# One cross-attention tile less, mean rows copied by DMA, a smaller warm-up memset, a weight check one step later, another order of banks

**Trace summary.** One profiled execution on the slowest core, in us unless ns is written; L12 is line 12 of the kernel. 1 busy time (PEld: TensorE's weight loads), 2 busy tenths in 40 slices (PEclk: granted clock), 3 DMA queues, 4 the chain that ended last, 5 costly groups with the idle time before them and its releaser, 6 DMA issues.

```text
span 365.0 us, 5043 instructions
## 1 busy us (share of the span) xinstructions
PE 355.5 (97%) x1768; PEld 297.1 (81%) x1768; DVE 278.1 (76%) x562; ACT 234.2 (64%) x417; POOL 63.9 (18%) x107
## 2 busy tenths in 40 slices
PE   8999999999999999999999999999999999999993
PEld 4888898877788888788889987888888888888892
DVE  3458878799999679794967659887669949666784
ACT  2144466895569867967876248467887677785811
POOL 2302462322042010001100200000110010000033
PEclk9999999999999999999999999999999999999998
DMA  7997892269595866977494115006676775960002
GB/s 235 345 253 262 275 344 83 82 206 186 162 368 178 266 194 194 251 215 235 127 280 135 57 60 190 4 2 194 194 221 188 210 233 147 272 202 2 0 31 93
DMA packets 28047, 65.47 MB, mean 179 GB/s; under 512 B 2225, under 2 KB 3186, under 8 KB 27634
## 3 DMA queue, kind: packets, MB, share of 16 engines
q0 software_dynamic: 17632, 36.70, 37.2%
q1 hardware_dynamic: 9730, 27.86, 21.8%
q10 hardware_dynamic: 656, 0.54, 0.6%
HBM read 52.51 MB, written 8.39 MB: 167 GB/s over the span
## 4 chain that ended last, share of the span: by engine, by line
PE 90%; DVE 6%; issue 1%; ACT 1%; POOLq 0%; POOL 0%; DVEq 0%; ACTq 0%
PE ps L1424 56%; PE ps L1384 9%; PE ps L1445 8%; PE ps L1289 3%; PE ps L1248 2%; PE ps L1302 2%; PE ps L1351 2%; PE ps L1252 2%; DVE R L1043 2%; PE ps L1343 1%; PE ps L1272 1%; PE ps L1312 1%; PE ps L1315 1%; DVE stats L858 1%; PE ps L1261 1%
## 5 line engine op out<-in xcount | busy, mean ns | idle before, releaser
L1424 PE MATMUL ps<-Z_hi,a_blk 128*128 128x512 f32 x448 | 174.5, 390 | 1.3 <-issue 0.7
L1424 PE MATMUL ps<-Z_lo,a_blk 128*128 128x512 f32 x448 | 174.3, 389 | 0.0
L996 DVE TENSOR_TENSOR Z_lo<-R,Z_hi 128x512 fp32r<-128x512 f32 x128 | 80.5, 684 | 42.0 <-ACT Z_hi L648 42.0
L1424 PEld LDWEIGHTS ps<-Z_hi,a_blk 128*128 128x128 f32 x448 | 84.1, 188 | 19.8 <-issue 2.4
L1424 PEld LDWEIGHTS ps<-Z_lo,a_blk 128*128 128x128 f32 x448 | 84.1, 188 | 17.3
L648 ACT CAST Z_hi<-R 128x512 fp32r<-128x512 f32 x128 | 70.3, 621 | 4.4 <-DVE R L1043 4.4
L702 ACT ACTIVATE R<-ps,scales 128x512 f32<-128x512 f32 x48 | 30.8, 686 | 13.9 <-PE ps L1424 13.9
L516 POOL DMA_DIRECT2D a_blk<-weight_sums x16 | 14.1, 880 | 116.7 <-PE ps L1424 116.6
L1445 PE MATMUL ps<-W_out,Z_hi 128*128 128x256 f32 x128 | 30.9, 284 | 0.0
L1445 PE MATMUL ps<-W_out,Z_lo 128*128 128x256 f32 x128 | 30.8, 283 | 0.0
L1043 DVE SCALAR_TENSOR_TENSOR R<-ps,scales,R 128x512 f32<-128x512 f32 x32 | 23.6, 743 | 9.3 <-ACT R L670 9.2
(11 more groups left out here) (116 smaller groups left out, 472.4 us busy)
## 6 DMA issues: line engine op xcount, KB each, us to landing
a_blk<-weight_sums POOLq DMA_DIRECT2D x16, 1024.0 KB, 5.6
a_blk<-in_ffn_w POOLq DMA_DIRECT2D x12, 1024.0 KB, 5.7
w_orig<-in_ffn_w SPq DMA_DIRECT2D x32, 352.0 KB, 3.9
prep<-in_ffn_w POOLq DMA_DIRECT2D x8, 512.0 KB, 8.0
weight_sums<-prep SPq DMA_DIRECT2D x2, 2048.0 KB, 8.7
xt<-in_x_tok SPq DMA_DIRECT2D x4, 512.0 KB, 8.3
W<-in_ffn_w POOLq DMA_DIRECT2D x1, 2048.0 KB, 9.1
x2T_kept_rows<-x2T_all SPq DMA_DIRECT2D x4, 512.0 KB, 2.6
```

The source lines that it names most:

```text
L996: nc.vector.tensor_tensor(Z[z][1][:, k, :], raw[:, k, :], Z[z][0][:, k, :].bitcast(F32), ALU.subtract).then_inc(z_ready[z], 1)
L1424: mm = nc.tensor.matmul(ps[:, banks[m], :], a[:, k, m * P:(m + 1) * P], z[part][:, k, :], start=(FRESH[p] and k == 0 and part == 0), stop= ...
```

**Starting point.**

- time, median of three: 366.98 us
- profiled execution: 366.7 us, span 365.0 us, granted clock 0.997
- TensorE matmul busy: 355.5 us (97%)
- TensorE weight load busy: 297.1 us (81%)
- VectorE busy: 278.1 us (76%)
- ScalarE busy: 234.2 us (64%)
- GpSimd busy: 63.9 us (18%)
- chain that ended last: PE 90%, DVE 6%, issue 1%, ACT 1%

**Computes.**

```python
x = layernorm(x + linear_attention(x))       # K = 64, elu(.)+1 features, causal running sums
x = layernorm(x + cross_attention(x, ctx))   # 16 heads of 64
x = layernorm(x + ffn(x))

# cross_attention, n_q = 2048, n_kv = 1601
mask = (j_idx % n_q == i_idx)                # key j belongs to query j alone
sim  = where(mask, q @ k.T * scale, max_neg)
out  = softmax(sim) @ v                      # query i < 1601: v[i]; the others: the mean of v
return out @ Wout + bout

# ffn, D = 256, hidden 1024; each linear is (x @ w) * s
h = silu(lin(x, w1, s1)) * lin(x, w2, s2)
h = gelu(lin(h, h1, t1))
h = gelu(lin(h, h2, t2))
return lin(h, w3, s3)
```

**Change tried.** The last chunk multiplies one tile: 65 key columns and 63 columns of the mean. The mean is still written to the three tiles behind, but from that tile's rows, of which the first 65 are not the mean; two DMAs from the sync queue then copy the mean rows over those. The memset ahead of the warm-up covers one of four tiles of `sT`, and the warm-up reads that tile four times. One look of the weight check moves from step 0 to step 1 of the second hidden layer. The bank orders change, with the wait for gate product 15 moved from the first to the third tile of the first hidden step.

```diff
@@ -50,9 +50,9 @@
 CHUNKS = S // T
 MEAN_TILE = -(-SC // P)
 TT = T // P
-LAST_CTX = MEAN_TILE + 1 - (CHUNKS - 1) * TT
+LAST_CTX = MEAN_TILE - (CHUNKS - 1) * TT
 LAST_KEYS = SC - (CHUNKS - 1) * T
-assert 0 < LAST_CTX <= TT
+assert LAST_CTX == 1 and P < 2 * LAST_KEYS < 2 * P
 EPS = 1e-5
 DEN_EPS = 1e-6
 EPS_ROW = 96
@@ -66,7 +66,7 @@
 HALF = FK // 2
 LOOKS = 32
 LOOK_COLS = WCOLS // LOOKS
-LOOKS_IN_STEP = [[0, 0, 0, 1, 2, 1, 1], [2, 1, 1, 2, 1, 1, 2], [2, 1, 1, 2, 1, 1, 1], [2, 1, 1, 2, 1, 1, 0]]
+LOOKS_IN_STEP = [[0, 0, 0, 1, 2, 1, 1], [1, 2, 1, 2, 1, 1, 2], [2, 1, 1, 2, 1, 1, 1], [2, 1, 1, 2, 1, 1, 0]]
 assert LOOK_COLS * LOOKS == WCOLS
 
 
@@ -93,9 +93,9 @@
 
 
 GATE_SLOTS = 2 * FK
-GATE_PAIRS = [[0, 2, 4], [4, 6, 0]]
-X_BANKS = [[4, 5, 6, 7], [2, 3, 0, 1], [2, 3, 6, 7], [0, 1, 4, 5]]
-Y_BANKS = [[2, 3, 0, 1], [4, 5, 6, 7], [0, 1, 4, 5], [2, 3, 6, 7]]
+GATE_PAIRS = [[0, 2, 4], [6, 4, 0]]
+X_BANKS = [[6, 7, 4, 5], [2, 3, 0, 1], [2, 3, 4, 5], [0, 1, 6, 7]]
+Y_BANKS = [[2, 3, 0, 1], [6, 7, 4, 5], [0, 1, 6, 7], [2, 3, 4, 5]]
 OUT_PAIRS = TT // 2
 PARTS = [(1, 0, 4), (0, 0, 4), (3, 0, 2), (3, 2, 4), (2, 0, 1), (2, 1, 2), (2, 2, 3), (2, 3, 4)]
 ACT_PARTS = (2, 3, 4, 5)
@@ -269,7 +269,7 @@
         num_copied, x2T_copied = sem("num_copied"), sem("x2T_copied")
         x1_made, x2_made, ctx_summed = sem("x1_made"), sem("x2_made"), sem("ctx_summed")
 
-        mean_step, tail_filled = sem("mean_step"), sem("tail_filled")
+        mean_step, tail_filled, mean_filled = sem("mean_step"), sem("tail_filled"), sem("mean_filled")
         sT_made, state_step, elu_made = sem("sT_made"), sem("state_step"), sem("elu_made")
         den_step, res1_made, res2_made = sem("den_step"), sem("res1_made"), sem("res2_made")
 
@@ -393,7 +393,15 @@
                     sp.wait_ge(out_made, j + 1 - sum(a < j for a in ACT_PARTS))
                 sp.dma_start(out[n, :, t0 * D:t1 * D], fin[n % 2][:, t0:t1, :]).then_inc(stored, 16)
 
+            def fill_ub_mean():
+                sp.wait_ge(u_copied, CHUNKS)
+                to = ub[(CHUNKS - 1) % 2]
+                for r in range(0, LAST_KEYS, P - LAST_KEYS):
+                    rows = min(P - LAST_KEYS, LAST_KEYS - r)
+                    sp.dma_start(to[r:r + rows, LAST_CTX:TT, :], to[LAST_KEYS:LAST_KEYS + rows, LAST_CTX:TT, :]).then_inc(mean_filled, 16)
+
             keep_x2T(0)
+            fill_ub_mean()
             keep_x2T(1)
             keep_sums(1)
             sp.wait_ge(prep_stored[1], 16)
@@ -825,7 +833,7 @@
 
         @block.vector
         def _(dve):
-            nc.vector.memset(sT[:, :, :], 0.0).then_inc(zeros_made, 1)
+            nc.vector.memset(sT[:, 0, :], 0.0).then_inc(zeros_made, 1)
             for i in range(2):
                 nc.vector.memset(qT[i][KH:P, :], 0.0)
                 nc.vector.memset(kT[i][KH:P, :], 0.0)
@@ -908,6 +916,8 @@
             def second_residual(n):
                 dve.wait_ge(x1_made, n + 1)
                 dve.wait_ge(u_copied, n + 1)
+                if n == CHUNKS - 1:
+                    dve.wait_ge(mean_filled, 16 * 2)
                 to = x2_all[:, n, :].rearrange("p (t d) -> p t d", d=D)
                 nc.vector.tensor_tensor(to, res1[n % 2][:, :, :], ub[n % 2][:, :, :], ALU.add).then_inc(res2_made, 1)
 
@@ -1284,7 +1294,7 @@
                         pe.wait_ge(tail_filled, 1)
                     if n:
                         pe.wait_ge(u_copied, n)
-                for t in (2 * half, 2 * half + 1):
+                for t in (2 * half, 2 * half + 1) if n < CHUNKS - 1 else range(LAST_CTX):
                     for k in range(DK):
                         mm = nc.tensor.matmul(u_ps[:, t, :], ctx_chunk[n % 2][:, k, t * P:(t + 1) * P], wvo[:, k, :],
                                               start=(k == 0), stop=(k == DK - 1))
@@ -1340,7 +1350,8 @@
 
             pe.wait_ge(zeros_made, 1)
             for _ in range(WARM_UP):
-                nc.tensor.matmul(ps[:, U_B, :], sT[:, 0, :], sT[:, :, :].rearrange("p t c -> p (t c)"), start=True, stop=True)
+                nc.tensor.matmul(ps[:, U_B, :].rearrange("p (t c) -> p t c", t=TT), sT[:, 0, :],
+                                 sT[:, 0, :].unsqueeze(1).to_broadcast([P, TT, P]), start=True, stop=True)
             pe.wait_ge(got_wqkv, 16)
             qkv(0, first=True)
             for half in range(2):
@@ -1406,6 +1417,7 @@
                             pe.wait_ge(gelu_made, 4 * HALF * (layer - 1) + C12 + m + 1)
                         elif p == 0 and m == 0:
                             pe.wait_ge(x2T_copied, 4 + 2 * s)
+                        elif p == 0 and m == 2:
                             pe.wait_ge(gate_made, GATE_SLOTS * s + 15)
                         elif p == 1:
                             pe.wait_ge(seeded, HALF * layer + m + 1)
```

**After the run.** Change in run time: -0.18%.

The changed kernel takes 366.47 us (median of 22 runs), the kernel before 367.04 us in as many runs beside it: a ratio of 0.9982, with a 95% interval of 0.9975 to 0.999. That is 0.57 us less where 2.0 us less were forecast, and 366.47 us lies above the range of 364.2 to 366.3 us. Medians here are over all runs; the ratios and intervals leave out the slow ones, more than 1.5% above the fastest run of their kernel, of which there were two, 371.36 us in the first experiment and 926.39 us in the fourth.

What follows compares the result with a forecast made beforehand. TensorE, busy for 97% of the span, was taken to bound the kernel. The terms 0.33 + 0.3 + 0.61 + 0.1 + 0.66 = 2.0 us off 366.98 gave 365.0 us, range 364.2 to 366.3.

Steps and rivals of the forecast that it cites:

- The weight check: Second hidden layer: with one look a step later, seeds are copied in time and TensorE's wait goes, 0.66 us won.
- The start: Warm-up: a memset of a quarter of the columns moves everything after it earlier by 0.33 us, if weights have landed.
- The cross attention: Last chunk: four dropped matmuls, 0.9 us, not counted; shorter mean filling on VectorE ahead of the split saves about 0.3 us.
- The banks: Gates to hidden layers: free banks first, no wait for a gate product; 0.61 us, about 0.1 at the second pair.
- The rival named in the prediction: First gates: VectorE does not move with TensorE, waits reappear in hidden steps, time stays 366.9 us; chance within 0.2%: 0.11.

Runs made afterwards that it cites:

- the first experiment: The changed kernel with the moved look put back to the first step of the second hidden layer: 368.37 us, ratio 1.0021 to the kernel before.
- the fourth: The changed kernel with the memset of all four tiles of sT and the warm-up on them as before: 366.21 us, ratio 0.9978 to the kernel before.

**Why the prediction was wrong: a look moved out of one wait made another.**

**The weight check is the step that failed, and the main cause.** A look is a check of a weight piece, rounded on ScalarE and compared on VectorE. The forecast was that TensorE's wait of 0.66 us in the second step of the second hidden layer goes when one look moves one step later, and that nothing comes back (steps are counted from 1). The wait went: by that step TensorE gained 0.82 us. But the pieces pass through two buffers, and a piece is loaded only when VectorE has compared the one two places ahead of it. In the later step VectorE compares behind eight sums for the steps to come, 4.8 us later than it could. So the next piece was asked for at 158.96 us, took 4.7 us beside a 1 MB weight block, and kept ScalarE idle for 4.08 us. By an estimate, a landing in 2.9 us, as for such a piece elsewhere in the trace, would have been in time; that was not tested. The gelus behind it came late, and TensorE lost 1.19 us up to the fifth step. I had counted where the look's own 0.8 us on ScalarE falls, and not when its buffer comes free: the term of 0.66 us gained was 0.37 us lost.

Two runs show it. With the two comparisons put ahead of the sums, and nothing else altered, the changed kernel took 364.87 us instead of 366.47, a ratio to the kernel before of 0.9944 (0.9931 to 0.9957), and that wait was gone. The moved look alone on the kernel before took 367.22 us against 367.0, no gain, and ScalarE waited 4.05 us for the same piece. A third run fits: with the look put back in the changed kernel the wait left the fourth step and stood in the second.

**The start was wrong too.** The warm-up of TensorE waits for a memset, and I counted 0.33 us for a smaller one, as far as the weights are there by then. The warm-up did begin 0.40 us earlier, but the weights are not there. The kernel before ran TensorE through to the product of wv and wout at 9.79 us, just after the first half of wout had landed (at 9.65 us, 7.5 us after its issue at 2.19). The changed kernel, where it landed at 10.15 us, stood idle for 1.80 us before the product, which started at 10.29 us. TensorE at the start of the kernel before, to set beside it:

```profile
5.11 3.07 PE L1248 MATMUL ps<-xT,wqkv 128*128 128x512 f32 x4
...
9.79 1.53 PE L1351 MATMUL ps<-wout,wv 128*128 128x256 f32 x6
```

With the full memset put back the changed kernel took 366.21 us, no slower, and the product started at 10.10 us. The smaller memset gains nothing here. In the three profiled executions with the full memset wout landed 7.5 to 7.8 us after its issue, in the three with the smaller one 8.0 us; whether the memset has a part in that stays open.

**The cross attention came out in size by luck.** Of the 0.86 us of the dropped tile (1.89 to 1.03) I counted nothing, because the first gate matmul was taken to wait for the split of x on VectorE. I counted 0.3 us there instead, for a shorter filling of the mean ahead of that split. From the start of the numerators in the last chunk (55.41 to 55.91 us, 0.50 late) to the third gate slot (0.24 late) 0.26 us were won. But the filling took 0.39 us for two instead of 0.51, so only 0.12 us were saved, and the split moved by 0.13 us against the numerators. The reading of the kernel before was off as well: TensorE came to the first gate matmul at 59.56 us with no idle time, so the split, done at 59.44, did not hold it up. In the changed kernel it does, as it ends at 59.81 and the gate starts at 59.87. The gain is TensorE's own shorter work, up to that new wait and one of 0.11 us ahead of it. No wait on the DMA of the mean rows shows: the second residual that reads them starts at 87.30 us instead of 87.07, 0.23 us late, much as TensorE is at its third gate slot.

**The banks held.** The forecast was that with the new order of banks the first matmul of a pair's hidden layers no longer waits for a gate product on VectorE. I counted 0.61 us at the first hidden layer and about 0.1 at the third. At the first, 0.77 us were measured: the matmul came 1.00 us behind the last gate matmul before, and 0.23 us after. At the third it is 0.24 us by where TensorE stands (from 0.03 us ahead at the fifth step of the second layer to 0.27 at the end of the fourth), and its first matmul came 0.34 us behind the last gate matmul before, and 0.22 us after. What I left out is that 0.14 us is lost again by the fifth step of the first layer, where the fourth step waits for the gelus of ScalarE, which stand behind a table load:

```profile
111.04 1.28 ACT L710 ACT_TABLE_LOAD   x1
112.33 2.42 ACT L710 ACTIVATE R<-ps,scales 128x512 f32<-128x512 f32 x4
```

**The sum.** By where TensorE stands in the two traces: +0.50 at the start, -0.26 in the cross attention, -0.78 and -0.24 by the banks, +0.14 in the first layer, -0.82 and +1.19 by the look, together -0.27 us. Against the forecast of -2.0 us the look is 1.03 us worse and the start 0.83 us worse. The medians gave -0.57; the profiled execution of the kernel before, at 366.7 us, was one of its faster ones, and that of the changed kernel, at 366.47, is its median. The rival named in the prediction, that VectorE lags behind and the waits come back in later hidden steps, had the right outcome in view, a gain that reappears as a later wait, but not the cause: with the comparisons put early and the look still moved, TensorE is as early in the second step (149.51 against 149.47 us) and finds no gap at the fourth.

**What to carry to other kernels.**

Before moving a piece of work that holds a buffer, follow the buffer and not only the work: who frees it, where that stands in the freeing engine's order, and when the next load can then start and land. A wait that a move takes away at one step should be looked for one buffer turn later. And work taken off the front of a kernel counts only up to the landing of the next load: read when that load lands, not only whether the engine had been idle.

**What the runs showed that I had not expected.**

A wait of TensorE can cost more than its own length. With the look put back in the changed kernel, TensorE was idle for 2.24 us in the second step of the second hidden layer. A granted clock of 0.50 from 154 to 156 us followed, and the step took 1.72 us more than its 7.25. In the changed kernel and the two others that waited in the fourth step TensorE was idle for 0.96 to 1.18 us there, and the granted clock stayed at 1.00 up to 172 us. The Trainium skill, "TensorE: Matmul & The Clock Gate", section "What's actually happening", tells of two states, 1.2 and 2.4 GHz; the 0.50 agrees, and so does the pitch of 0.43 instead of 0.23 us.

At the start the first four QKV matmuls took 3.07 us together in the kernel before and 2.00 us in the changed one. That cannot be put down to the smaller memset: in the two other profiled kernels that had it they took 2.82 and 2.33 us, and in the two others with the full one 2.72 and 2.45 us. The wait for wout swallowed the difference.
